# Last product of a block made during the next block, with other places for the inner units and for the splits

**Trace summary.** How to read it: one execution, slowest core, us unless ns; L and a number is a source line. 1 busy time by engine, 2 the same in 40 slices (tenths; PEclk the granted TensorE clock), 3 DMA queues, 4 the chain that set the end, 5 groups by cost and what they waited for, 6 DMA issues and landing times.

```text
span 1557.3 us, 19060 instructions
## 1 busy us (share of the span) xinstructions
PE 1516.3 (97%) x7072; PEld 1198.0 (77%) x7072; DVE 1047.5 (67%) x1579; ACT 609.3 (39%) x957; POOL 319.2 (20%) x336
## 2 busy tenths in 40 slices
PE   9999999999999999999999999997999899988998
PEld 9955666666588888888888888886888678877887
DVE  5545455545578776987689876798666767568664
ACT  5633233323334343444334433254444533454332
POOL 1333222223222422114301134001420223000000
PEclk9999999999999999999999999999999999999999
DMA  9676766667552554224631245234443654464542
GB/s 363 237 247 232 243 203 215 204 206 232 199 199 82 182 190 146 90 87 157 221 137 65 112 138 180 88 135 149 155 125 124 233 176 162 135 236 139 170 168 99
DMA packets 102379, 267.20 MB, mean 172 GB/s; under 512 B 11792, under 2 KB 30352, under 8 KB 98448
## 3 DMA queue, kind: packets, MB, share of 16 engines
q1 hardware_dynamic: 57072, 169.50, 32.4%
q0 software_dynamic: 23424, 79.71, 14.3%
q10 hardware_dynamic: 21792, 16.78, 3.3%
HBM read 169.44 MB, written 96.50 MB: 171 GB/s over the span
## 4 chain that ended last, share of the span: by engine, by line
PE 90%; DVE 5%; DMA 4%; issue 1%; ACT 1%; SPq 0%; DVEq 0%; ACTq 0%
PE ps_o L883 11%; PE ps_o L885 11%; PE ps_o L884 11%; PE ps_s L883 10%; PE ps_s L885 10%; PE ps_s L884 10%; PE ps_w L938 3%; PE ps_o L926 3%; PE ps_w L926 3%; PE ps_t L883 2%; PE ps_o L938 2%; PE ps_t L885 2%; PE ps_t L884 2%; DVE r_lo L1576 2%; DMA h_scratch<-c_sb 2%; PE ps_t L984 2%
## 5 line engine op out<-in xcount | busy, mean ns | idle before, releaser
L883 PE MATMUL ps_o<-v_hi,pt_hi 128*128 128x512 f32 x512 | 205.6, 402 | 1.2 <-DVE v_stage L1469 1.2
L883 PE MATMUL ps_s<-m_hi,x_hi 128*128 128x512 f32 x512 | 200.7, 392 | 0.4 <-DVE m_lo L1444 0.4
L885 PE MATMUL ps_o<-v_hi,pt_lo 128*128 128x512 f32 x512 | 200.2, 391 | 0.0
L885 PE MATMUL ps_s<-m_hi,x_lo 128*128 128x512 f32 x512 | 199.5, 390 | 0.0
L884 PE MATMUL ps_o<-v_lo,pt_hi 128*128 128x512 f32 x512 | 199.5, 390 | 0.0
L884 PE MATMUL ps_s<-m_lo,x_hi 128*128 128x512 f32 x512 | 199.3, 389 | 0.0
L1504 DVE TENSOR_TENSOR probs<-ps_s,sbias 128x512 f32<-128x512 f32 x64 | 44.1, 689 | 131.3 <-PE ps_s L885 93.4
L1185 ACT ACTIVATE pt_hi<-ps_t 128x512 fp32r<-128x512 f32 x64 | 38.2, 597 | 238.4 <-PE ps_t L984 238.4
L1568 DVE TENSOR_TENSOR l_lo<-l_raw,l_hi 128x512 fp32r<-128x512 f32 x168 | 121.9, 761 | 2.9 <-ACT l_hi L1194 2.8
L883 PEld LDWEIGHTS ps_s<-m_hi,x_hi 128*128 128x128 f32 x512 | 96.1, 188 | 29.9 <-issue 9.7
L1537 DVE SCALAR_TENSOR_TENSOR acc<-ps_o,tanh_g,acc 128x512 f32<-128x512 f32 x128 | 93.1, 745 | 38.1 <-PE ps_o L885 37.9
(11 more groups left out here) (182 smaller groups left out, 3153.0 us busy)
## 6 DMA issues: line engine op xcount, KB each, us to landing
v_scratch<-v_stage POOLq DMA_DIRECT2D x96, 256.0 KB, 5.4
m_raw<-m_scratch SPq DMA_DIRECT2D x12, 2048.0 KB, 8.8
v_raw<-v_scratch SPq DMA_DIRECT2D x12, 2048.0 KB, 9.4
m_scratch<-m_stage POOLq DMA_DIRECT2D x48, 384.0 KB, 5.8
r_raw<-r_scratch SPq DMA_DIRECT2D x18, 1024.0 KB, 8.0
wo_ring<-wo SPq DMA_DIRECT2D x32, 512.0 KB, 5.5
l_raw<-w SPq DMA_DIRECT2D x64, 256.0 KB, 4.2
wq_ring<-wq_t SPq DMA_DIRECT2D x24, 512.0 KB, 4.8
```

The costliest lines, as they stand in the source:

```text
L883: pe.matmul(ps, w_hi_ap, m_hi_ap, start=first, stop=False, skip_group_check=resumed)
L885: return pe.matmul(ps, w_lo_ap, m_hi_ap, start=False, stop=final, skip_group_check=resumed)
```

**Timings so far.**

- time, median of 3 (range): 1558.24 us (1556.08 to 1558.77)
- the profiled execution: 1559.47 us, span 1557.3 us
- TensorE busy: 1516.3 us, 97%
- VectorE busy: 1047.5 us, 67%
- ScalarE busy: 609.3 us, 39%
- GpSimd busy: 319.2 us, 20%
- chain that ended last: TensorE 90%, VectorE 5%, DMA 4%

**Computes.**

```python
x = x + jnp.tanh(g_xattn[0]) * attention(layernorm(x), ctx, ...)
x12 = jnp.einsum('bsk,mk->bsm', layernorm(x), w12) + b12
x1, x2 = jnp.split(x12, 2, axis=-1)
x4 = jax.nn.silu(x1) * x2
x = x + jnp.tanh(g_ffn[0]) * (jnp.einsum('bsn,mn->bsm', x4, w3) + b3)
```

**Patch.** TensorE follows a list, ORDER, in which product 6 of a block comes after product 0 of the next block. Product 6 is accumulated in bank U on top of products 0, 3 and 5, after VectorE's sum 2 has read U, and no longer started afresh in W. The copy into c21_sb and the sum 3 are gone: the hidden units of the first half (h0) and output 3 are made from U directly, in the next block. Hidden units of the second half (h1) have their own place, h1_late, from block 4 on, and wait for the store there; h0 has h0_sb. Stores are issued at other places. Of a generation's right operands, three (2, 3, 4) are split in the block before the generation and two (5, 6) in its first block; it was two and three. Waits that counted products go by DONE, a product's number in ORDER, and the four loads for mixing w3 and the loads of right operands 14 and 15 are issued one block later.

```diff
+ORDER = [(0, 0)]
+for _blk in range(BLOCKS):
+    ORDER += [(_blk, _j) for _j in range(1, PRODUCTS - 1)]
+    ORDER += [(_blk + 1, 0)] if _blk + 1 < BLOCKS else []
+    ORDER += [(_blk, PRODUCTS - 1)]
+DONE = {_product: _n + 1 for _n, _product in enumerate(ORDER)}
-R_SPLIT = {(0, "start"): 4, (0, "first"): 5, (0, "mixed"): 6}
+R_SPLIT = {(0, "start"): 4, (0, "first"): 5, (0, "late"): 6}
 for _g in range(1, GENS):
     R_SPLIT.update({(GEN * _g - 2, "second"): 7 * _g, (GEN * _g - 2, "third"): 7 * _g + 1,
-                    (GEN * _g - 1, "second"): 7 * _g + 2, (GEN * _g - 1, "third"): 7 * _g + 3,
-                    (GEN * _g, "start"): 7 * _g + 4, (GEN * _g, "first"): 7 * _g + 5, (GEN * _g, "mixed"): 7 * _g + 6})
+                    (GEN * _g - 1, "mixed"): 7 * _g + 2, (GEN * _g - 1, "second"): 7 * _g + 3,
+                    (GEN * _g - 1, "third"): 7 * _g + 4, (GEN * _g, "start"): 7 * _g + 5,
+                    (GEN * _g, "first"): 7 * _g + 6})
...
+        h1_late = at("h1_late", [P, HALF], F32, 198 * KB)
...
-        c21_sb = at("c21_sb", [P, HALF], F32, top[0])
+        h0_sb = at("h0_sb", [P, HALF], F32, top[0])
...
+        def h1_sb(blk):
+            return c12_sb if blk < 4 else h1_late
...
             def block_product(blk, j):
...
-                bank_of = (u, w, v, u, v, u, w)[j]
-                starts = j in (0, 1, 2, 6)
+                bank_of = (u, w, v, u, v, u, u)[j]
+                starts = j in (0, 1, 2)
...
-                if j == 0 and blk >= 2:
-                    pe.wait_ge(sum_made, 4 * (blk - 1))
+                if j == 0 and 2 <= blk < 2 * GEN + 2:
+                    pe.wait_ge(h_made, 2 * (blk - 1))
+                if j == 0 and blk >= 2 * GEN + 2:
+                    pe.wait_ge(out_made, 4 * (blk - 1 - 2 * GEN))
...
                 if j == 6:
-                    pe.wait_ge(sum_made, 4 * blk + 1)
+                    pe.wait_ge(sum_made, 3 * blk + 3)
...
-            for blk in range(BLOCKS):
-                for j in range(PRODUCTS):
-                    block_product(blk, j)
+            for blk, j in ORDER:
+                block_product(blk, j)
...
             def copy_product(blk, k):
...
                 if 1 <= blk <= 2 * GEN:
                     act.wait_ge(h_made, 2 * blk)
-                    if k >= 2:
-                        act.wait_ge(h_stored[3 - k], 16 * blk)
+                    if k == 2 and blk <= 4:
+                        act.wait_ge(h_stored[1], 16 * blk)
...
             for blk in range(BLOCKS):
+                split_right_hi_at(blk, "start")
...
                 if 1 <= blk <= 2 * GEN:
-                    store_hidden(blk - 1)
+                    store_hidden(blk - 1, 1)
...
+                copy_product(blk, 0)
+                if 1 <= blk <= 2 * GEN:
+                    store_hidden(blk - 1, 0)
...
                 copy_product(blk, 2)
+                split_right_hi_at(blk, "late")
...
+                split_right_hi_at(blk, "mixed")
                 if more:
                     split_left_hi(blk + 1, 2)
                     split_left_hi(blk + 1, 3)
-                    split_left_hi(blk + 1, 4)
-                split_right_hi_at(blk, "mixed")
                 if blk < 2 * GEN:
                     silu(blk, 1)
-                copy_product(blk, 3)
                 split_right_hi_at(blk, "second")
                 if more:
+                    split_left_hi(blk + 1, 4)
                     split_left_hi(blk + 1, 5)
+                split_right_hi_at(blk, "third")
+                if more:
                     split_left_hi(blk + 1, 6)
-                split_right_hi_at(blk, "third")
...
             def hidden_units(blk, k):
-                lin, gate = ((c22_sb, c12_sb), (c21_sb, c11_sb))[k]
-                to = (c12_sb, c21_sb)[k]
-                dve.wait_ge(sum_made, 4 * blk + 3 + k)
                 dve.wait_ge(silu_ready, 2 * blk + 2 - k)
-                nc.vector.tensor_tensor(to[:, :], lin[:, :], gate[:, :], ALU.mult).then_inc(h_made, 1)
+                if k == 0:
+                    dve.wait_ge(sum_made, 3 * blk + 3)
+                    if blk == 4:
+                        dve.wait_ge(b3_added, BATCH * T)
+                    if blk >= 5:
+                        dve.wait_ge(h_stored[1], 16 * blk)
+                    nc.vector.tensor_tensor(h1_sb(blk)[:, :], c22_sb[:, :], c12_sb[:, :], ALU.mult).then_inc(h_made, 1)
+                else:
+                    f = FC + blk % GEN
+                    dve.wait_ge(product_done, DONE[blk, 6])
+                    if blk >= 1:
+                        dve.wait_ge(h_stored[0], 16 * blk)
+                    nc.vector.scalar_tensor_tensor(out=h0_sb[:, :], in0=block_banks[blk % 2][0][:, :],
+                                                   scalar=b12_sb[:, f:f + 1], in1=c11_sb[:, :],
+                                                   op0=ALU.add, op1=ALU.mult).then_inc(h_made, 1)
...
                 split_right_lo_at(blk, "start")
+                if 1 <= blk <= 2 * GEN:
+                    hidden_units(blk - 1, 1)
+                if blk > 2 * GEN:
+                    output(blk - 1, 3)
                 block_sum(blk, 0)
...
                 split_right_lo_at(blk, "first")
+                split_right_lo_at(blk, "late")
                 if more:
                     mix_left(blk + 1)
                     split_left_lo(blk + 1, 0)
...
                     split_left_lo(blk + 1, 2)
-                    split_left_lo(blk + 1, 3)
                 split_right_lo_at(blk, "second")
                 block_sum(blk, 2)
-                if more:
-                    split_left_lo(blk + 1, 4)
                 if hidden:
                     hidden_units(blk, 0)
                 else:
                     output(blk, 2)
+                if more:
+                    split_left_lo(blk + 1, 3)
+                    split_left_lo(blk + 1, 4)
+                    split_left_lo(blk + 1, 5)
                 split_right_lo_at(blk, "third")
-                block_sum(blk, 3)
-                if hidden:
-                    hidden_units(blk, 1)
-                else:
-                    output(blk, 3)
                 if more:
-                    split_left_lo(blk + 1, 5)
                     split_left_lo(blk + 1, 6)
+            output(BLOCKS - 1, 3)
```

More of the change, by code:

```diff
@@ L495, in free_left @@
             if n >= 0:
-                eng.wait_ge(product_done, PRODUCTS * (n // PRODUCTS) + L_PLACE.index(n % PRODUCTS) + 1)
+                eng.wait_ge(product_done, DONE[n // PRODUCTS, L_PLACE.index(n % PRODUCTS)])
         def wait_x2_mixed(eng, pairs):
@@ L697, in load_right @@
                 if before >= 0:
-                    sp.wait_ge(product_done, PRODUCTS * (GEN * (before // PRODUCTS) + GEN - 1) + before % PRODUCTS + 1)
+                    sp.wait_ge(product_done, DONE[GEN * (before // PRODUCTS) + GEN - 1, before % PRODUCTS])
                 if gen == 2 and j in (0, 1, 4):
@@ L749, in _ @@
                     load_right(8)
[L750 to L754, removed]
+                if GEN < blk <= GEN + HC:
+                    if blk == GEN + 1:
+                        sp.wait_ge(product_done, DONE[GEN - 1, PRODUCTS - 1])
+                    load_w3_mix(blk - GEN - 1)
+                if blk == 2 * GEN - 2:
                     sp.wait_ge(w3_mix_out, 32 * HC)
@@ L761, in _ @@
                 if blk == 2 * GEN - 1:
-                    sp.wait_ge(product_done, PRODUCTS * blk + 6)
+                    sp.wait_ge(product_done, DONE[blk, 5])
                 if 2 * GEN - 1 <= blk < BLOCKS - 1:
@@ L1042, in block_product @@
                     wait_both(pe, ("A", NS - 1, 1))
-                if j == 0 and blk >= 2:
-                    pe.wait_ge(sum_made, 4 * (blk - 1))
+                if j == 0 and 2 <= blk < 2 * GEN + 2:
+                    pe.wait_ge(h_made, 2 * (blk - 1))
+                if j == 0 and blk >= 2 * GEN + 2:
+                    pe.wait_ge(out_made, 4 * (blk - 1 - 2 * GEN))
                 if j in (3, 4, 5):
-                    pe.wait_ge(copied, 4 * blk + j - 2)
+                    pe.wait_ge(copied, 3 * blk + j - 2)
                 if j == 6:
-                    pe.wait_ge(sum_made, 4 * blk + 1)
+                    pe.wait_ge(sum_made, 3 * blk + 3)
                 s, r = left_slot(blk, j), (PRODUCTS * gen + j) % R_SLOTS
@@ L1055, in _ @@
             last_on_t1 = [turn for turn in TURNS if BANK[turn] == 2][-1]
-            for blk in range(BLOCKS):
-                for j in range(PRODUCTS):
-                    block_product(blk, j)
-                    if (blk, j) in LATE_TOKENS:
-                        transpose_tokens("L2", BATCH - 1, LATE_TOKENS[blk, j])
+            for blk, j in ORDER:
+                block_product(blk, j)
+                if (blk, j) in LATE_TOKENS:
+                    transpose_tokens("L2", BATCH - 1, LATE_TOKENS[blk, j])
         @block.scalar
@@ L1281, in copy_product @@
                 u, v, _ = block_banks[blk % 2]
```

(66 more changed lines are left out.)

**Effect.** Faster: a run takes 1.1% less time than it did.

The changed kernel takes 1540.8 us (median of 4, 1540.11 to 1541.79) against 1558.32 us: ratio 0.9891, 95% interval 0.9874 to 0.9908. The profiled execution took 1540.32 us with a span of 1538.5 us, 18.8 us shorter than before. TensorE is busy 1510.3 us of it, 98%.

The account below looks back on a forecast made before the run. The prediction took TensorE to bound the block stage, losing time only where right operands are exchanged. The 24.3 us lost there, less 6 us given back, made 18 us saved, so 1540 us, range 1528 to 1554 us.

Parts of the forecast that it names:

- The main cause: Where new right operands come in, TensorE loses 24.3 us: waits for the last product's operand and for stores, plus a slow clock.
- one product more ahead of the last one covers its wait: Blocks 8 and 16: another product, 2.7 us, ahead of the last one, counted towards hiding its wait of about 5 us.
- and the operand's split must also come earlier: Blocks 8 and 16: four mixing operations and two left splits leave VectorE's way to that operand, 3.7 us; together 6.4 us.
- I give back 3 us at each exchange: Blocks 7 and 15: three right splits, 7.1 us of VectorE, make 19.6 us in an 18.9 us block; 3 us lost each.
- The loss: Two 40 us stretches at the switches hold 122 and 126 matmuls against 178: 24.3 us missing, 16.4 us of it idle.
- The end: At the end of the kernel, the removed sum is worth 0.6 us, counted as nothing.
- The way to a slower time: Last product needs VectorE's third sum within one product's time; half a microsecond missed in 24 blocks makes 1566 us; slower 0.08.

**Why the prediction was right.**

It forecast 1540 us, from 1528 to 1554; the measured time is 1540.8 us. The mechanism was right, one term of it was not needed, and two sizes were off; that they cancelled was luck.

**The main cause.** In the block stage TensorE ran without a gap (178 matmuls of 0.225 us in 40 us), except where a generation's right operands are exchanged. There the seventh and last product of a block waited for its right operand (4.6 and 2.7 us), a product of the block ahead for a copy held by a store (2.5 and 3.0 us), others for operands and copies (6.1 us in all), and the mean granted clock was 0.90 and 0.91 over 40 us. 126 matmuls were missing around the two exchanges, 28.4 us; after, 36, 8.1 us. The waits for the last product's operand and for the stores are gone, as forecast, and the slow clock nearly: 0.96 and 1.00. Nothing else brought time that these counts can tell; the start lost 1.6 us. (That the wait of the last product was for its right operand, which the prediction took from the code, the trace bears out: at the first exchange VectorE ends that split at 1249.5 us, and the product starts at 1249.63 us.)

**The step "one product more ahead of the last one covers its wait" held, but not by the 2.7 us alone.** With the new order and its accumulation, the splits and the place of the hidden units as before, the kernel took 1541.7 us, practically the whole gain. That gain is not the later product's alone, since no copy waited for a store there either: one such copy is dropped with the old bank, and the store that the other needs was issued 1.3 us earlier and landed in 3.7 us instead of 12.2 us. Taking the waits for stores away and nothing else gave 1550.1 us; adding the later product to that, with its old bank, copy and sum kept, gave 1544.0 us, some 6 us less (ratios 0.9924 to 0.9958 and 0.9885 to 0.9927). Its waits fell there from 4.6 and 3.5 us to 0.4 us in all, but in part because another product now waited 3.0 us ahead of it at each exchange.

**The step "and the operand's split must also come earlier" was not needed.** The prediction added 3.7 us saved on VectorE's way to the 2.7 us of room, to get above a wait of 5 us. Putting the split back behind that work cost nothing that can be told: 1542.3 us for 1540.8 us, ratios 0.9874 to 0.9907 and 0.9874 to 0.9908. The 5 us was the mean of three waits, one of which (7.7 us) is at the start of the stage; those at the exchanges were 4.6 and 2.7 us, so 2.7 us of room covers the second and leaves 1.9 us of the first. What covers the rest (the copy and the sum that the new order drops, or the store that lands earlier) was not tried part by part.

**The gains do not add up.** New places alone, for both halves of the hidden units, took 8.7 us off (1550.1 us), the splits three and two alone about 12 us (1546.9 us), both with the old order about 21.6 us (1537.2 us). The order with its accumulation alone took 17.1 us off (1541.7 us), and with all three the kernel takes 1540.8 us. Both ways empty the same gap, so the second brings nothing; and with the old order and the other two the kernel is even 3.6 us faster than the changed one. The prediction, which read one trace, could not see that and did not say that one part would do. By the matmuls, 2.5 us of the 3.6 us lie at the exchanges (25 missing for 36) and 1.1 us at the start (322 in 80 us for 317). The waits for sum 2, VectorE's third sum of a block (3.8 us at the two exchanges), which the old order does not have, may be the reason of the first part; that was not tried by itself.

**The step "I give back 3 us at each exchange" had the right place and was small by a quarter.** 18 matmuls are missing at each, 4.0 us. About 2 us of it is the last product waiting for VectorE's sum 2, which reads the bank it accumulates in (1.8 and 2.0 us). The reason that the prediction gave, three splits in one block, is borne out: with two there and three in the next block, the wait was 0.3 to 0.6 us there and 1.8 and 1.3 us in the next. So the loss goes with the third split, and moving that one gains nothing (33 and 37 matmuls missing, for 36).

**The loss was undercounted.** The prediction took 24.3 us from two stretches of 40 us; in the 40 us ahead of the first another 17 matmuls, 3.8 us, were missing. Against that stand 2.1 us too little given back and 1.6 us at the start, where it counted nothing. By the matmuls, 28.4 - 8.1 - 1.6 = 18.7 us, for a forecast of 24.3 - 6 = 18.3 us; the medians of the times differ by 17.5 us.

**The end.** The removed last sum, 0.6 us, was counted as nothing, rightly: the last product of all now waits 0.9 us for sum 2 of its block.

**The way to a slower time did not occur.** Half a microsecond missed in each of 24 blocks would show in settled stretches; there TensorE is busy 40.00 of 40 us. (Half a microsecond in 24 blocks is 12 us; how the prediction comes from that to 1566 us it does not say.)

**What to carry to other kernels.**

When one product waits at a change of operands, either giving it a later place in TensorE's order or bringing its operand earlier may fill the gap. The two gains need not add (here 17.1 and 21.6 us apart, 17.5 us together), so time each alone before all are kept; and look in the trace whether the wait that an edit was to leave in place is still there. A wait that is a few microseconds long can cost more than its length where a lower clock follows it (here 28.4 us for 18.9 us of idle time), so count the matmuls that are missing from the stretch and not the idle time. A product accumulated on top of a bank that is still to be read can buy a new wait for that read (here 1.8 and 2.0 us).

**What the runs showed of the hardware.**

In these runs the length of a gap did not tell whether a lower clock follows it. In the chain of the kernel before, behind the 4.6 us gap at the first exchange, matmuls are 0.43 us apart and later 0.23 us, the two levels 1.2 and 2.4 GHz (start, length, what):

```profile
1250.39 0.43 PE ps_t L884
...
1256.29 0.23 PE ps_o L884
```

The Trainium skill, "TensorE: Matmul & The Clock Gate", in Part 1 on the HAM clock gate, states that the setting of this gate takes two values only, half and full rate (1.2 and 2.4 GHz). The two distances, nearly a factor of two, agree.

In the changed kernel a gap of 1.8 us was followed by a granted clock of 0.65 (the columns are those of the stretches above, in steps of 4 us):

```profile
1220.00:1224.00 4.00, 2.17 (x10) 1.54 (x9) 3.30 (x4) 4.00 (x6) 0.00 (x0) 1.00 0.87 357
1224.00:1228.00 4.00, 4.00 (x13) 3.18 (x13) 4.00 (x6) 2.87 (x4) 0.00 (x0) 0.65 0.47 139
```

With the order and its accumulation alone, the splits and the hidden units' place put back, a gap as long was followed by full clock:

```profile
1240.00:1244.00 4.00, 2.19 (x10) 1.51 (x10) 3.90 (x6) 1.51 (x3) 0.00 (x0) 1.00 0.00 0
1244.00:1248.00 4.00, 4.00 (x18) 3.29 (x19) 3.67 (x6) 0.97 (x3) 0.00 (x0) 1.00 0.46 136
```

In the changed kernel itself, the gap of 2.0 us at the second exchange was followed by 1.00. And with the later product started afresh in its old bank W, waits of 3.0 us at both exchanges came with a mean clock of 0.96 over 40 us at the first and 1.00 at the second.

A store of 256 KB of hidden units took from 2.5 to 14.3 us from issue to landing in the kernel before between 1180 and 1260 us. Issued at 1204.04 us, with the right operands' loads from 1204.2 us on, it took 12.2 us; issued at 1202.70 us in the changed kernel with the splits and the place put back, ahead of loads that begin at 1206.4 us, it took 3.7 us. That the loads are the reason was not tried.
